# Two-layer graph attention: attention scores written to memory as rows, one shift from a product, conversions on another engine

### Which function is being tuned?

```python
# layer one: four kinds of edge, a masked softmax over products of features
hw = hidden[None, :, :] * W[:, None, :]
e = leaky_relu(einsum('knd,md->knm', hw, hidden) + b[:, None, None], 0.2)
alpha = where(adj == 1, e[0], -9e15)
alpha = where(adj == 2, e[1], alpha)      # 3 and 4 likewise
out = softmax(alpha, axis=-1) @ hidden
...
# layer two: s[i] + t[j], masked by adj > 0
h = input @ W
e = (h @ a1)[:, None] + (h @ a2)[None, :]
e = where(e > 0, e, 0.2 * e)
attention = softmax(where(adj > 0, e, -9e15), axis=1)
out = elu(attention @ h)
```

### What was edited?

- s and t of a chunk (512 values each, one per partition and tile) were stored in words of 4 bytes each; now TensorE transposes them to eight rows of 128, ScalarE copies those out of PSUM, and eight rows of 512 bytes are stored. The store stands later in the queue's order.
- The largest t of chunk 0 came from a store and a broadcast load of t; now one fp32 product of 128 x 512 puts t on all partitions in PSUM, and VectorE reduces it from there. TensorE waits for that reduction.
- The small loads of layer one's weights move from SyncE's to ScalarE's queue, and the preparation of the first rows is put before that of the weights.
- From chunk 1 on, the odd halves of the mask are converted on VectorE in place of GpSimd.

```diff
             def store_s(c):
-                sp.wait_ge(st_made, c + 1)
-                sp.dma_start(s_kept[slots(c), :].rearrange("t p -> p t"), st[:, slots(c), 0],
-                             allow_slow_non_contiguous=True).then_inc(s_stored, 16)
+                sp.wait_ge(rows_kept, c + 1)
+                sp.dma_start(st_kept[c].rearrange("j i p -> (j i) p"), st_rows[:, :]).then_inc(s_stored, 16)
...
-                    if c == 2:
-                        sp.dma_start(t_kept.rearrange("t p -> p t"), st[:, slots(0), 1],
-                                     allow_slow_non_contiguous=True).then_inc(t_stored, 16)
-                if c == 2 and q == STORE_S + 2:
-                    sp.wait_ge(t_stored, 16)
-                    sp.dma_start(s_b[:, 1, :], t_kept.rearrange("t p -> (t p)").rearrange("(a n) -> a n", a=1).to_broadcast([P, CW])
-                                 ).then_inc(t_landed, 16)
...
-            store_s(C - 2)
             for g in range(ADJ_RING, C * K // 4):
-                if g == 6:
+                if g == 4:
+                    store_s(C - 2)
+                if g == 7:
                     store_s(C - 1)
...
-                convert(p)                     # GpSimd
+                if c == 0:
+                    convert(p)
...
+            def spread_t():
+                pe.wait_ge(uT_kept, 1)
+                nc.tensor.matmul(accs[0][:, 0:CW], w1x[:, 1:2].to_broadcast([P, P]), uT[:, :], start=True, stop=True).then_inc(t_spread, 1)
+                pe.wait_ge(top_made, 1)
+
+            def turn_st(c):
+                pe.wait_ge(st_made, c + 1)
+                if c < C - 2:
+                    pe.wait_ge(closing, 10 * (c + 1) + 6)
+                else:
+                    pe.wait_ge(hW_kept, 2 * (c + 1))
+                to = accs[(c + 1) % 2 if c < C - 2 else c % 2]
+                nc.tensor.transpose(to[0:2 * CB, CW:CW + P], st[:, slots(c), :].rearrange("p t i -> p (t i)"),
+                                    ident[:, :]).then_inc(st_turned, 1)
...
+            def keep_rows(c):
+                act.wait_ge(st_turned, c + 1)
+                wait(act, s_stored, 16 * c)
+                nc.scalar.activation(st_rows[:, :], accs[(c + 1) % 2 if c < C - 2 else c % 2][0:2 * CB, CW:CW + P],
+                                     ACT.Copy).then_inc(rows_kept, 1)
...
             def set_top():
-                dve.wait_ge(t_landed, 16)
-                link(nc.vector.tensor_reduce(top[:, :], s_b[:, 1, :], AX.X, ALU.max))
+                dve.wait_ge(t_spread, 1)
+                link(nc.vector.tensor_reduce(top[:, :], accs[0][:, 0:CW], AX.X, ALU.max))
...
+                if p % 2 and K <= p + AHEAD < PAIRS:
+                    convert(p + AHEAD)         # VectorE
```

More of the change, by code:

```diff
@@ L47 @@
 TURN_U, KEEP_U, PROJECT, KEEP_HW = 9, 14, 13, 1
-KEEP_ST, STORE_S, SET_TOP, SCALE_ROWS = 2, 3, 8, 9
+KEEP_ST, TURN_ST, KEEP_ROWS, STORE_S, SCALE_ROWS = 2, 5, 8, 6, 9
 FILL, TABLE_HIGH, TABLE_LOW = (10, 11), (12, 13), (14, 15)
 LAST_TURN_U, LAST_PROJECT, LATE_SUMS = 4, 6, 12
+LAST_TURN_ST, LAST_KEEP_ROWS = (2, 10), (5, 13)
 def two_layer_graph_attention(nc, x, adj, w0, b0, w1, a1, out):
@@ L145, in two_layer_graph_attention @@
         s_col = sb("s_col", [P, T], F32)
+        st_rows = sb("st_rows", [2 * CB, P], F32)
         k_col = [sb(f"k_col{i}", [P, T], F32) for i in range(2)]
@@ L163, in two_layer_graph_attention @@
         mask_kept = nc.dram_tensor("mask_kept", [N, N], BF16, kind="Internal").ap()
-        s_kept = nc.dram_tensor("s_kept", [T, P], F32, kind="Internal").ap()
-        t_kept = nc.dram_tensor("t_kept", [CB, P], F32, kind="Internal").ap()
+        st_kept = nc.dram_tensor("st_kept", [C, CB, 2, P], F32, kind="Internal").ap()
         zp = [ctx.enter_context(nc.psum_tensor(f"zp{r}", [P, PW], F32)) for r in range(2)]
@@ L204, in two_layer_graph_attention @@
         hW_made, hW_kept, st_made = sem("hW_made"), sem("hW_kept"), sem("st_made")
-        s_stored, t_stored, t_landed = sem("s_stored"), sem("t_stored"), sem("t_landed")
+        t_spread, st_turned, rows_kept, s_stored = (sem(s) for s in ("t_spread", "st_turned", "rows_kept", "s_stored"))
         s_landed = [sem(f"s_landed{r}") for r in range(2)]
@@ L286, in wait_converted @@
         def wait_converted(eng, p):
-            if p % 2:
-                eng.wait_ge(converted_pool, p // 2 + 1)
-            elif p < K:
+            if p < K:
+                eng.wait_ge(converted_pool if p % 2 else converted_dve, p // 2 + 1)
+            elif p % 2:
                 eng.wait_ge(converted_dve, p // 2 + 1)
@@ L352, in store_s @@
             def store_s(c):
-                sp.wait_ge(st_made, c + 1)
-                sp.dma_start(s_kept[slots(c), :].rearrange("t p -> p t"), st[:, slots(c), 0],
-                             allow_slow_non_contiguous=True).then_inc(s_stored, 16)
+                sp.wait_ge(rows_kept, c + 1)
+                sp.dma_start(st_kept[c].rearrange("j i p -> (j i) p"), st_rows[:, :]).then_inc(s_stored, 16)
             def load_s(c):
                 sp.wait_ge(s_stored, 16 * (c + 1))
-                if c < 2:
-                    sp.wait_ge(top_made, 1)
-                else:
+                if c >= 2:
                     sp.wait_ge(relued, K * (c - 1))
-                sp.dma_start(s_b[:, c % 2, :],
-                             s_kept.rearrange("t p -> (t p)").rearrange("(a n) -> a n", a=1)[:, cols(c, CW)].to_broadcast([P, CW])
-                             ).then_inc(s_landed[c % 2], 16)
+                sp.dma_start(s_b[:, c % 2, :].rearrange("p (j n) -> p j n", n=P),
+                             st_kept[c:c + 1, :, 0, :].to_broadcast([P, CB, P])).then_inc(s_landed[c % 2], 16)
             load_x(0)
-            sp.dma_start(w0T[:, :], w0.rearrange("k d -> d k"), allow_slow_non_contiguous=True).then_inc(w0_landed, 16)
-            sp.dma_start(w0all[:, :, :], w0.rearrange("(a k) d -> a k d", a=1).to_broadcast([P, KINDS, D])).then_inc(w0_landed, 16)
-            sp.dma_start(bias0[:, :], b0.rearrange("(a k) -> a k", a=1).to_broadcast([P, KINDS])).then_inc(w0_landed, 16)
             load_x(1)
@@ L579, in project @@
                 pe.wait_ge(uT_kept, c + 1)
+                if c < C - 1:
+                    wait(pe, rows_kept, c)
                 for j in range(CB):
@@ L600, in _ @@
                     turn_u(c - 1)
+                if k == TURN_ST and c >= 2:
+                    turn_st(c - 2)
                 if k == PROJECT and c >= 1:
+                    if c == 1:
+                        spread_t()
                     project(c - 1)
@@ L626, in mix1_opening @@
                         if j == 2:
-                            pe.wait_ge(hW_kept, 2 * C)
+                            pe.wait_ge(rows_kept, C)
                     else:
@@ L667, in late_sums @@
                 pe.wait_ge(h1_totaled, 1)
-                pe.wait_ge(hW_kept, 2 * (C - 1))
+                pe.wait_ge(rows_kept, C - 1)
                 nc.tensor.matmul(accs[0][:, 0:D], h1_total[:, 0:1].to_broadcast([P, P]), w1x[:, 2:D + 2],
@@ L684, in _ @@
                             project(C - 1)
+                        if q in LAST_TURN_ST:
+                            turn_st(C - 2 + LAST_TURN_ST.index(q))
                         if q == LATE_SUMS:
@@ L811, in table_high @@
                 nc.scalar.activation(tables[:, i, slots(c), 0:TC], full[:, i, :, :], ACT.Copy).then_inc(table_hi, 1)
+            nc.scalar.dma_start(w0all[:, :, :], w0.rearrange("(a k) d -> a k d", a=1).to_broadcast([P, KINDS, D])).then_inc(w0_landed, 16)
+            nc.scalar.dma_start(w0T[:, :], w0.rearrange("k d -> d k"), allow_slow_non_contiguous=True).then_inc(w0_landed, 16)
+            nc.scalar.dma_start(bias0[:, :], b0.rearrange("(a k) -> a k", a=1).to_broadcast([P, KINDS])).then_inc(w0_landed, 16)
             act.wait_ge(consts_set, 5)
             load_table(ACT.Sqrt)
+            make_h(0)
             act.wait_ge(w_ready, 1)
@@ L818, in _ @@
             load_table(ACT.Exp)
-            make_h(0)
             keep_turned(0)
@@ L843, in _ @@
                         keep_hW(c - 2)
+                    if k == KEEP_ROWS:
+                        keep_rows(c - 2)
                     if k == SCALE_ROWS:
@@ L888, in _ @@
                                 table_high(C - 2, i)
+                        if q in LAST_KEEP_ROWS:
+                            keep_rows(C - 2 + LAST_KEEP_ROWS.index(q))
                         if q == 7:
@@ L1117, in _ @@
             norm_stats(0)
+            norm_stats(1)
+            norm(0)
             prepare_w0()
-            norm(0)
-            norm_stats(1)
+            norm(1)
             convert(0)
-            norm(1)
             norm_stats(2)
@@ L1166, in _ @@
                         close(c - 1, 4)
+                if p == 2 * K:
+                    set_top()
                 if 2 <= c < C:
@@ L1169, in _ @@
                         keep_st(c - 2)
-                    if k == SET_TOP and c == 2:
```

(1 more changed line is left out.)

### What did one profiled run look like?

One profiled execution on the slowest core, in us unless ns is written; L12 is line 12 of the kernel. 1 busy time (PEld: TensorE's weight loads), 2 busy tenths in 40 slices (PEclk: granted clock), 3 DMA queues, 4 the chain that ended last, 5 costly groups with the idle time before them and its releaser, 6 DMA issues.

```text
span 747.4 us, 17164 instructions
## 1 busy us (share of the span) xinstructions
PE 679.5 (91%) x6985; PEld 551.8 (74%) x6985; DVE 632.6 (85%) x990; ACT 568.2 (76%) x738; POOL 163.5 (22%) x126
## 2 busy tenths in 40 slices
PE   0899999959998998999998999989599999999995
PEld 0587877746776776776776776889488888888884
DVE  3699799857997997997997997996798898898883
ACT  3897788847878887887876887885697697697771
POOL 3344224202414513513511720210000000000000
PEclk9999999988999999999999999999999999999998
DMA  7779677599779779878859859917488868877810
GB/s 235 253 242 330 198 235 254 171 24 354 232 105 300 257 123 277 268 160 232 259 180 201 290 171 163 257 11 139 84 201 179 177 152 174 179 156 167 180 37 17
DMA packets 211780, 142.41 MB, mean 191 GB/s; under 512 B 140017, under 2 KB 177137, under 8 KB 211697
## 3 DMA queue, kind: packets, MB, share of 16 engines
q1 hardware_dynamic: 211056, 139.17, 73.7%
q0 software_dynamic: 640, 2.10, 0.8%
HBM read 72.03 MB, written 35.67 MB: 144 GB/s over the span
## 4 chain that ended last, share of the span: by engine, by line
PE 57%; issue 16%; DVE 11%; ACT 11%; another core or an unknown queue 4%; DMA 1%; SPq 0%; POOLq 0%; POOL 0%; DVEq 0%; ACTq 0%
PE zp L662 10%; PE accs L660 10%; PE accs L559 7%; ACT gentle L773 5%; PE zp L534 4%; PE zp L530 4%; PE zp L532 4%; PE zp L531 4%; DVE split L1063 3%; DVE prob L1052 3%; PE accs L562 2%; PE accs L563 2%; PE accs L565 2%; ACT steep L772 2%
## 5 line engine op out<-in xcount | busy, mean ns | idle before, releaser
L772 ACT ACTIVATE steep<-zp,shift,scale 128x1024 f32<-128x1024 f32 x128 | 154.2, 1205 | 93.3 <-PE zp L534 54.7
L662 PE MATMUL zp<-tables,split 128*128 128x258 f16 x784 | 173.0, 272 | 0.0
L660 PE MATMUL accs<-tables,mask 128*128 128x258 f16 x784 | 173.0, 273 | 0.0
L860 ACT ACTIVATE steep<-s_b,st 128x512 bf16<-128x512 f32 x256 | 160.5, 711 | 3.3 <-DVE split L1199 3.2
L460 POOL TENSOR_SCALAR mask<-adj_in 128x1024 bf16<-128x1024 int32 x64 | 123.1, 1930 | 154.9 <-PE zp L534 68.8
L773 ACT ACTIVATE gentle<-zp,shift,slope 128x1024 f32<-128x1024 f32 x128 | 153.7, 1201 | 0.0
L562 PE MATMUL accs<-hcat,split 128*128 128x129 f16 x672 | 120.4, 220 | 17.9 <-DVE split L1063 10.2
L1052 DVE TENSOR_TENSOR prob<-steep,gentle 128x1024 f32<-128x1024 f32 x84 | 109.9, 1308 | 29.3 <-ACT gentle L773 27.8
L534 PEld LDWEIGHTS zp<-far,mask 128*128 128x128 bf16 x1024 | 79.2, 98 | 63.8 <-issue 4.5
L565 PE MATMUL accs<-hcat,split 128*128 128x129 f16 x672 | 120.1, 218 | 2.2 <-issue 2.2
L563 PE MATMUL accs<-hcat,split 128*128 128x128 f16 x672 | 120.4, 222 | 0.0
(11 more groups left out here) (166 smaller groups left out, 1035.1 us busy)
## 6 DMA issues: line engine op xcount, KB each, us to landing
adj_in<-in_adj_dram SPq DMA_DIRECT2D x64, 1024.0 KB, 7.2
mask_kept<-mask SPq DMA_DIRECT2D x64, 512.0 KB, 3.6
xs<-in_x_dram SPq DMA_DIRECT2D x8, 256.0 KB, 7.9
s_b<-s_kept SPq DMA_DIRECT2D x8, 256.0 KB, 3.8
out_dram<-u POOLq DMA_DIRECT2D x8, 256.0 KB, 3.3
adj_in<-mask_kept SPq DMA_TRANSPOSE x32, 6.5
w0all<-in_L_gnn_W_dram SPq DMA_DIRECT2D x1, 256.0 KB, 4.3
s_b<-t_kept SPq DMA_DIRECT2D x1, 256.0 KB, 9.4
```

The costliest lines, as they stand in the source:

```text
L660: nc.tensor.matmul(U[j][:, 0:HT], over[:, r, blk], tables[:, 0, t, :], start=False, stop=(t == T - 1), skip_group_check=True)
L662: mm = nc.tensor.matmul(V[j][:, 0:HT], under[:, under_slot(c * K + k), blk], tables[:, 1, t, :], start=False, stop=(t == T - 1), skip_grou ...
L772: nc.scalar.activation(steep[:, r, :], zp[r][:, :], ACT.Exp, bias=shift[:, 8:9], scale=scale0[:, 0:1])
L860: ins = nc.scalar.activation(relu[:, n % RELU_RING, i * CW:(i + 1) * CW], s_b[:, c % 2, :], ACT.Relu, bias=st[:, t, 1:2])
```

### What were the times without the change?

| what | before |
| --- | --- |
| time, median of 3 runs | 742.65 us (741.63 to 744.83) |
| profiled execution: time, span | 749.21 us, 747.4 us |
| TensorE matmul busy | 679.5 us, 91% |
| VectorE busy | 632.6 us, 85% |
| ScalarE busy | 568.2 us, 76% |
| GpSimd busy | 163.5 us, 22% |
| packets in the DMA queues, of them under 512 B | 211,780, 140,017 |
| starts of the projections of five following chunks, from the chain of work that ended last | 136.17, 203.09, 261.81, 319.94, 377.96 us |
| VectorE idle until the first weights' load (bias) landed | 4.6 us |

### What did the forecast say?

With the stall gone, TensorE and VectorE, each needing about 54 us a chunk, were taken to bound layer one; gains of 14.5, 8, 4 and 2 us sum to 28.5 us, giving 714 us, range 701 to 728 us.

### Did it help?

The kernel now needs 3.7% less time.

The kernel after takes 715.98 us (714.7 to 717.62, four runs) beside 743.74 us for the kernel before (741.63 to 745.27, four runs): a ratio of 0.963, 95% interval 0.9596 to 0.9664, or 27.8 us. Its profiled execution took 716.23 us, with a span of 714.4 us. Beside the later runs the kernel before took 753.14 and 746.79 us, so kernels of different calls are compared by their ratios and by the lengths of their chunks.

The account below looks back on a forecast made before the run.

Parts of the forecast that it names:

- The stall as a queue of adjacency blocks: Layer one, chunks 2 to 7: ScalarE's 38.6 us of waits are adjacency blocks queued behind the 4-byte store; 512-byte rows remove them.
- The conversions' cost: VectorE, later chunks: eight conversions add 5.5 us, casts free of GpSimd collisions return about 4 us, leaving some 54 us.
- The chunk's floor: Later chunks of layer one: 55.5 us each with TensorE and VectorE nearly full; five chunks gain 2.9 us each, 14.5 us.
- The product for the shift: Chunk 2: gains 11.4 us less about 3 us of TensorE waiting for the new product's reduction, 8 us.
- The turn and the start: Turn to layer two: 4 us of ScalarE's 5.5 us wait; start: about 2 us of the 4.6 us wait for weights.

### Why was the prediction nearly right in its sum, and not in its cause?

**The main cause.** The kernel before lost its time to stalls of ScalarE, behind which the other engines ran dry: 38.6 us in six stalls in chunks 2 to 7 and 5.5 us at the turn to layer two, and the kernel after has none of them. In chunks 3 to 7, which give 18.8 us of the gain, the stall came with SyncE's hold at the store of s: SyncE stood there 9.8 us until s was made, and then issued s in 512 words of 4 bytes, two mask stores and two adjacency loads within 5 us; packets of 46 ns behind the words took up to 7.1 us. Putting the store of the kernel before three blocks later in the queue, with the words and GpSimd's conversions left, brought the chunks from 58.4 to 54.6 us and the time from 746.8 us, which the kernel before took beside this run, to 732.7 us. Putting it one block earlier, in a kernel whose conversions were on VectorE and whose chunks took 54.2 us, brought 59.5 us and 759.9 us, part of it by adjacency blocks that came late. So the hold is shown. That the words are needed beside it is argued and not shown: packets jam behind words (229 take over 1.5 us in the kernel before, one in the kernel after), and with rows, the later place and the conversions on GpSimd SyncE was held up to 5.9 us without a stall; but rows stored at the old place, with the full hold, were not run. The change undid both conditions at once: rows for words, a later place for the store, and conversions that no longer let SyncE run ahead. Why the engines stop while packets jam stays open.

The stall of chunk 2, 12.2 us, stands behind words of s and of t. With the conversions alone moved to VectorE SyncE was hardly held there (2.0 us), and a stall of 6.7 us stayed. With t from the product and s in words at the new place it is gone, and the chunk takes 56.1 us as in the kernel after; which of the two did it was not run apart.

**The stall as a queue of adjacency blocks: the step that failed.** The prediction read the stall as adjacency blocks that queue behind the words, and held that rows of 512 bytes remove it. With rows and the conversions still on GpSimd the stall is indeed gone (718.1 us, where the kernel before took 753.1 us beside it), but the store's place had changed too, and the later place alone, words and all, removes the stalls of chunks 3 to 7. The blocks were not what ScalarE waited for in the kernel before: in chunk 4 the matmuls of its next logits end at 280.9 us, so that their mask was there, and it went on at 285.4 us. And the words are not enough: with the conversions alone moved to VectorE, words and all, the kernel took 724.9 us, where the same reading gave 736 us or more (the kernel before again at 753.1 us). With the words put back into the kernel after, at the store's new place, it took 723.0 us.

**The conversions' cost: right in kind, mis-sized.** The prediction charged eight conversions of 0.69 us, 5.5 us a chunk, gave back 4 us for casts no longer slowed by GpSimd, and put VectorE at 54 us a chunk. Measured over whole chunks, VectorE's busy time went from 52.9 to 51.7 us: it got back more than it paid. Twelve casts a chunk, 0.96 us each on average before and 0.69 us after (chunks 3 to 6), give back 3.2 us of it, the other instructions the rest; the prediction counted casts alone. A cast that began at 272.26 us, beside a GpSimd conversion from 271.73 to 273.25 us, took 1.53 us and ended at 273.79 us. The Trainium skill, "SBUF — State Buffer", section Who interferes with whom, says that VectorE in its two-port modes and GpSimd contend for one pair of ports, which the instruction that issues first holds to its end; this cast, which ended 0.54 us behind the conversion, agrees. Put back on GpSimd, the conversions made the chunks 54.6 us, against 54.2 us: over seven chunks an estimated 3 us of the result by themselves.

**The chunk's floor: mis-sized.** Predicted were chunks of 55.5 us, for waits between two nearly full engines. They take 54.2 us, with TensorE busy 53.8 us of it. Chunks 3 to 7 gained 18.8 us (16.9 + 1.9), where 14.5 us were counted.

**The product for the shift: right.** Predicted was 11.4 us of gain in chunk 2 less 3 us of TensorE's wait, 8 us. Chunk 2 gained 10.9 us. Before it, at the end of TensorE's chunk 1, 4.1 us were lost: the product itself, 1.1 us, and TensorE's wait of 3.1 us for VectorE's reduction. That leaves 6.8 us. In the 10.9 us a term is counted that the prediction lacked: behind TensorE's idle time the granted clock was 0.50, the lower level of 1.2 GHz, as in the stretch of 139.0 to 140.5 us, where a matmul takes 0.63 us and 0.38 us later; the projection took 1.88 us in place of 0.95 us.

**The turn and the start: right.** Counted were 4 and 2 us; measured 4.3 and 3.1 us. At the turn it is the store's place that counts, as predicted: ScalarE's wait is also gone with words at the new place, and stayed (6.0 us) with the conversions alone moved. The weights' queue was not tried alone; the 3.1 us are the two traces' difference at the first exponential.

The sum was 28.5 us. The two profiled executions give 33.0 us by the same terms, and the medians 27.8 us, because the profiled execution of the kernel before was 5.5 us above its median. So part of the nearness is luck: the terms were 4.5 us too small for the executions that they were read from, and the largest of them rests on a stall whose cause was misread.

### What carries over to other kernels?

A store of single words may jam the DMA engines, for 3 to 11 us behind 512 words of 4 bytes in these runs, and what that costs depends on what is issued behind it: look for a queue engine that waits long at a small store and then issues several large transfers at once, and move the store to where its data is long made. When two edits each take away the same stall, their gains don't add; run each alone before one is credited. An engine that converts far ahead isn't harmless: it sets when the queue reaches its next in-order wait.

### What did the runs show of the hardware that was not expected?

Engines stop with all their data on chip while packets jam. In chunk 2 of the kernel before, TensorE stood 7.75 us between two matmuls of one group, which no semaphore parts:

```profile
169.55 0.27 PE L562 MATMUL accs<-hcat,split 128*128 128x129 f16 x1 [7.75 <-issue]
```

The stretch of that wait, its busy times (TensorE's matmuls and weight loads, VectorE, ScalarE, GpSimd), granted clock, DMA share and GB/s, shows all of them stopped:

```profile
161.80:169.50 7.70, 0.00 (x1) 0.10 (x1) 0.00 (x0) 0.00 (x0) 0.00 (x0) 0.53 0.51 14
```

The jam there ran from 150.6 to 169.5 us. What the engines lacked is open. The Trainium skill, "Runtime: NRT & Kernel Launch", section Instruction fetch mechanics, says that an engine fetches its instructions by its own DMA queue, in blocks of 16 KiB. The traces have such packets (57 of 16,384 bytes before), and none starts between 269.0 and 288.4 us, around the stall of 280 to 285 us. But ScalarE went on at 285.4 us, before the next one, and none starts between 258.1 and 275.9 us either in the kernel before with the conversions alone moved to VectorE, whose engines don't stop. So a late fetch isn't shown as the cause, and these times speak rather against it.

GpSimd is slowed too: with VectorE filled, its addition on 128 x 4 elements, 0.23 us at best, takes up to 4.59 us, where the kernel before took at most 1.12 us (min, median, max in ns; after):

```profile
L441 POOL TENSOR_SCALAR vare<-mv x16: 229/542/4588, 8.1 to 473.3; 128x4 f32<-128x4 f32 x16
```

Through the five longest of them, 4.5 us each, VectorE was idle for 0.04 us at most; that VectorE is the cause was not tried alone.
